# Another global order of turns for five engine queues in an eight-stage transformer kernel

**Profile.** One profiled execution on the slowest core, in us unless ns is written; L12 is line 12 of the kernel. 1 busy time (PEld: TensorE's weight loads), 2 busy tenths in 40 slices (PEclk: granted clock), 3 DMA queues, 4 the chain that ended last, 5 costly groups with the idle time before them and its releaser, 6 DMA issues.

```text
span 1332.1 us, 25943 instructions
## 1 busy us (share of the span) xinstructions
PE 1270.7 (95%) x8634; PEld 894.7 (67%) x8634; DVE 935.0 (70%) x3610; ACT 903.3 (68%) x2511; POOL 775.7 (58%) x852
## 2 busy tenths in 40 slices
PE   7799779999998999999999999999999999999997
PEld 4255356667754676777777677786787877776655
DVE  5888998867759687857667354688587678656254
ACT  6748799878675788766777666557678757765131
POOL 1898886658538576666575666436534434433435
PEclk9669999999999999999999999999999999999999
DMA  8652100110043000012200200301010002001430
GB/s 280 173 149 76 32 2 2 57 57 1 1 123 106 1 1 1 2 57 73 65 2 1 64 1 1 130 1 65 12 74 1 2 20 70 1 1 56 119 96 24
DMA packets 26373, 66.76 MB, mean 50 GB/s; under 512 B 2944, under 2 KB 7808, under 8 KB 25472
## 3 DMA queue, kind: packets, MB, share of 16 engines
q1 hardware_dynamic: 26240, 65.10, 16.4%
HBM read 61.74 MB, written 3.34 MB: 49 GB/s over the span
## 4 chain that ended last, share of the span: by engine, by line
PE 79%; DVE 9%; ACT 5%; POOL 3%; issue 2%; DMA 1%; POOLq 0%; SPq 0%; DVEq 0%; ACTq 0%
PE bank L1217 69%; PE bank L1221 10%; ACT arena L1669 3%; DVE arena L1936 2%; DVE arena L2127 2%; ACT L1669 1%; DVE stats L1939 1%; DVE stats L1950 1%; ACT bank L1669 1%; DVE arena L2193 1%; POOL arena L2499 1%; POOL stats L2490 1%; POOL arena L2567 1%; DVE arena L2191 0%; ACT X L1669 0%
## 5 line engine op out<-in xcount | busy, mean ns | idle before, releaser
L1669 ACT ACTIVATE arena<-arena 128x256 f32<-128x256 f32 (+4 forms) x804 | 355.6, 447 | 31.6 <-DVE arena L2193 14.6
L1669 ACT ACTIVATE arena<-bank 128x512 f32<-128x512 f32 (+3 forms) x358 | 194.6, 570 | 199.7 <-PE bank L1217 143.7
L1217 PE MATMUL bank<-XT,W 128*128 128x512 f32 (+1 forms) x720 | 288.3, 532 | 0.3 <-DVE arena L1936 0.2
L1217 PEld LDWEIGHTS bank<-W,arena 128*128 128x128 f32 x1888 | 229.3, 192 | 43.7 <-issue 32.4
L2514 POOL TENSOR_TENSOR arena<-arena 128x512 f32<-128x512 f32 (+2 forms) x108 | 170.7, 1594 | 139.0 <-DVE arena L1936 65.3
L1217 PE MATMUL bank<-W,arena 128*128 128x128 f32 (+1 forms) x1888 | 239.6, 277 | 4.3 <-DVE arena L2127 3.8
L1217 PE MATMUL bank<-arena 128*32 128x128 f32 (+8 forms) x2864 | 219.9, 333 | 7.4 <-DVE arena L2205 4.0
L2566 POOL TENSOR_TENSOR arena<-arena 128x256 f32<-128x256 f32 x192 | 119.5, 622 | 178.4 <-DVE arena L2199 177.6
L1217 PEld LDWEIGHTS bank<-arena 128*32 128x32 f32 (+4 forms) x2864 | 147.0, 150 | 79.3 <-issue 52.4
L2567 POOL TENSOR_TENSOR arena<-arena 128x512 f32<-128x512 f32 x192 | 200.0, 1042 | 0.0
L1221 PE MATMUL bank<-CF,arena 128*128 128x128 f32 x1312 | 183.6, 278 | 12.2 <-POOL arena L2567 7.2
(11 more groups left out here) (153 smaller groups left out, 1709.8 us busy)
## 6 DMA issues: line engine op xcount, KB each, us to landing
arena<-rws SPq DMA_DIRECT2D x44, 512.0 KB, 5.7
arena<-rep SPq DMA_DIRECT2D x62, 256.0 KB, 5.1
arena<-rws SPq DMA_DIRECT2D x8, 384.0 KB, 11.1
W<-w SPq DMA_DIRECT2D x1, 2692.0 KB, 9.4
W<-w SPq DMA_DIRECT2D x1, 2316.0 KB, 9.3
W<-w SPq DMA_DIRECT2D x1, 2124.0 KB, 9.0
XT<-wkq SPq DMA_DIRECT2D x4, 512.0 KB, 5.2
W<-w SPq DMA_DIRECT2D x1, 2005.0 KB, 15.4
```

Of the source, the lines that this page charges most:

```text
L1217: return e.matmul(o, lhsT, rhs, start=start, stop=stop, skip_group_check=True)
L1669: return e.activation(o, a, func, **kw)
```

**Starting point.**

- median of 3 runs: 1326.44 us (1324.71 to 1334.17)
- the profiled execution: 1333.95 us, span 1332.1 us
- mean granted TensorE clock: 0.97
- busy: TensorE / VectorE / ScalarE / GpSimd: 1270.7 / 935.0 / 903.3 / 775.7 us
- chain that ended last: TensorE 79%, VectorE 9%, ScalarE 5%, GpSimd 3%

**Computes.**

```python
x_dbl = jnp.einsum('bld,ed->ble', u, x_proj_w)
dt, Bm, Cm = jnp.split(x_dbl, [DT_RANK, DT_RANK + D_STATE], axis=-1)
delta = jax.nn.softplus(jnp.einsum('blr,dr->bld', dt, dt_proj_w) + dt_proj_b)
dA = jnp.exp(jnp.einsum('bld,dn->lbdn', delta, A))
dBu = jnp.einsum('bld,bln,bld->lbdn', delta, Bm, u)
def step(h, t):
    dA_t, dBu_t, c_t = t
    h = dA_t * h + dBu_t
    return (h, jnp.einsum('bdn,bn->bd', h, c_t))
```

**Change tried.** Nearly every number in `TURNS` is set anew; no step, no dependence and no instruction is added. Four durations in `PARTS` change, and these enter only the replay. The part numbers move least in stages 4 to 6 and most in stages 0 and 1 of the first three chunks. A few parts change engine: in stage 0 the products `0.hc` on VectorE go from 7, 3, 4 and 10 of 16 (chunks 0, 1, 2, 3) to 8, 4, 5 and 9.

```diff
-    ... "0.in": ("P3.58 A.68", "P.87 V2.85 A.68"), ...
+    ... "0.in": ("P3.58 A.68", "P.87 V2.95 A.68"), ...
-    ... "4.v": "P1.00 V1.25", ... "6.p": ("P.86 V.82", "P.86 A.82"),
+    ... "4.v": "P1.04 V1.47", ... "6.p": ("P.88 V1.06", "P.88 A.94"),
...
-    ("0.n", 0, 0): (11, 15, 16, 19, 26), ("0.in", 0, 0): (29, 38, 90, 104, 120), ("0.dt", 0, 0): (39, 46, 54), ("0.dr", 0, 0):
+    ("0.n", 0, 0): (11, 13, 14, 18, 21), ("0.in", 0, 0): (27, 41, 86, 102, 114), ("0.dt", 0, 0): (42, 47, 53), ("0.ln", 0, 0):
...
-        ("0.st", 0, 0): (133, 140, 167, 174, 185, 193, 203, 207, 213, 218, 227, 231, 242, 251, 257, 260)
+        ("0.st", 0, 0): (123, 131, 172, 178, 186, 192, 198, 202, 207, 215, 228, 231, 246, 250, 259, 264)
-        ("0.hc", 0, 0): (199, -154, -186, 181, -190, -211, -217, 234, 245, 238, -241, -255, -265, -259, 264, 266)
+        ("0.hc", 0, 0): (163, -190, -194, -205, -221, -217, 213, 235, 244, 255, 240, -258, -251, -262, 269, 273)
-        ("0.n", 0, 1): (14, 17, 18, 23, 52), ("0.in", 0, 1): (98, 116, 271, 275, 312)
+        ("0.n", 0, 1): (12, 15, 17, 26, 28), ("0.in", 0, 1): (97, 110, 260, 276, 331)
-        ("0.n", 0, 2): (1, 2, 3, 4, 5), ("0.in", 0, 2): (12, 20, 37, 40, 73), ("0.dt", 0, 2): (21, 25, 27)
+        ("0.n", 0, 2): (1, 2, 3, 4, 5), ("0.in", 0, 2): (8, 19, 35, 38, 77), ("0.dt", 0, 2): (22, 25, 29)
-        ("0.f", 0, PREP): (9, 13), ("0.b", 0, PREP): (22, 33), ("4.l", 0, PREP): (67, 131, 315, 196)
+        ("0.f", 0, PREP): (16, 20), ("0.b", 0, PREP): (23, 34), ("4.l", 0, PREP): (75, 141, 296, 197)
...
-    ("7.up", 7, 0): (3707, 3711, 3713, 3717, 3723, 3727, 3715, 3734, 3744, 3743, 3747, 3748, 3752, 3756, 3757, ...
+    ("7.up", 7, 0): (3696, 3710, 3713, 3711, 3722, 3727, 3732, 3737, 3744, 3751, 3755, 3756, 3717, 3738, 3758, ...
```

More of the change, by code:

```diff
@@ L377 @@
 TURNS = {
[34 rows of a table removed]
[L412 to L415, removed]
[50 rows of a table removed]
-        1875), ("1.a", 1, PREP): (61, 78, 81), ("2.t", 2, 0): (997, 1000, 1009, 1002, 1008, 1016, 1056, 1063, 1067, 1062, 1066,
[22 rows of a table removed]
-        (2062, 2067, 2073, 2078, -2080), ("3.b", 3, PREP): (392, 396), ("3.p", 3, PREP): (394, 417, 427, 433, 447, 457, 481, 491),
[34 rows of a table removed]
[34 rows of a table added]
+        (1378, 1389), ("0.e", 0, 3): (1390, 1395, 1401, 1404), ("0.w", 0, PREP): (6,), ("0.a", 0, PREP): (7, 9, 10), ("0.f", 0,
+        PREP): (16, 20), ("0.b", 0, PREP): (23, 34), ("4.l", 0, PREP): (75, 141, 296, 197), ("4.k", 0, PREP): (111,), ("4.a", 0,
+        PREP): (203, 211, 160, 170, 333, 370, 226, 239), ("4.g", 0, PREP): (222, 234, 173, 175, 373, 388, 298, 302), ("4.st", 0,
+        PREP): (281, 179, 393, 308), ("1.n", 1, 0): (383, 387), ("1.kq", 1, 0): (395, 406, 411, 410, 416, 425), ("1.r", 1, 0):
[50 rows of a table added]
+        1875), ("1.a", 1, PREP): (60, 71, 74), ("2.t", 2, 0): (996, 1002, 1007, 1004, 1009, 1019, 1054, 1061, 1065, 1062, 1066,
[22 rows of a table added]
+        (2063, 2068, 2073, 2079, -2081), ("3.p", 3, PREP): (392, 417, 435, 440, 445, 453, 495, 511), ("3.b", 3, PREP): (394, 396),
[34 rows of a table added]
@@ L524 @@
         2329), ("4.y", 4, 2): (2331,), ("4.w", 4, 2): (2333, 2336), ("f", 4, 2): (2339, 2342, 2345, 2347, -2351), ("4.qk", 4, 3):
[4 rows of a table removed]
[4 rows of a table added]
         2478, 2481, 2476, 2480, 2483, 2485, 2479, 2484, 2488, 2491, 2486, 2490, 2492, 2495, 2522, 2526, 2529, 2532, 2519, 2521,
[6 rows of a table removed]
-        (2572, 2575), ("f", 4, 3): (2577, 2579, 2581, 2583, -2585), ("load", 4, PREP): (1240,), ("4.c", 4, PREP): (1304,), ("4.b",
-        4, PREP): (1312, 1328), ("5.r", 5, 0): (1976, 1979, 1983, 1992), ("5.wt", 5, 0): (1998, 2007), ("5.up", 5, 0): (2003,
[15 rows of a table removed]
@@ L553 @@
-        ("load", 5, PREP): (1880,), ("6.qk", 6, 0): (2623, 2628, 2660, 2656, 2666, 2669, 2829, 2833, 2835, 2913, 2915, 2937, 3009,
[53 rows of a table removed]
-        3665, 3670, 3672), ("load", 6, PREP): (2587,), ("6.a", 6, PREP): (2614,), ("6.b2", 6, PREP): (2737, 2752), ("7.up", 7, 0):
[22 rows of a table removed]
[6 rows of a table added]
+        (2572, 2575), ("f", 4, 3): (2577, 2579, 2581, 2583, -2585), ("load", 4, PREP): (1242,), ("4.b", 4, PREP): (1299, 1326),
+        ("4.c", 4, PREP): (1305,), ("5.r", 5, 0): (1975, 1979, 1983, 1992), ("5.wt", 5, 0): (1998, 2007), ("ew", 5, 0): (2009,),
[15 rows of a table added]
@@ L630 @@
+        ("load", 5, PREP): (1880,), ("6.qk", 6, 0): (2621, 2628, 2660, 2668, 2673, 2676, 2826, 2832, 2835, 2902, 2916, 2938, 3008,
[53 rows of a table added]
+        3665, 3669, 3672), ("load", 6, PREP): (2587,), ("6.a", 6, PREP): (2614,), ("6.b2", 6, PREP): (2737, 2752), ("7.up", 7, 0):
[22 rows of a table added]
         7, PREP): (2920,)}
```

**Estimate beforehand.** The prediction took TensorE as the bound, nearly full from 268 us on, with gains only in the front: 1326.4 us less 5 us of scan waits gives 1321 us, range 1308 to 1332 us.

**Outcome.** New time over old: 0.9965, so close to no change.

The changed kernel takes 1324.29 us (median of 18 runs, 1316.43 to 1325.14), the kernel before 1326.26 us (median of 18, 1324.62 to 1334.7). The ratio is 0.9965, 95% interval 0.9952 to 0.9979: a small gain of 0.35%, about 4.6 us. The changed kernel's profiled execution took 1324.48 us.

A forecast was written before the change was run, and what follows sets the result against it.

The forecast's parts named there:

- Only the front can gain: TensorE is nearly always busy from 268 us on; a better front can draw on 61 us of idle and low-clock time.
- The scan of stage 0 holds TensorE: First 200 us: TensorE waits 16.2 us on the state-space scan; the new order takes back about a third, 5 us.
- Moving one product of each front chunk to VectorE: Each of the three front chunks gives VectorE one more product of state and C, 0.7 us each.
- The clock moves the sum by a few us either way: In stage 0, the clock was expected to move by a few us in either direction.
- The prediction's rival: New matmul gaps in the front hold the lower clock some 15 us more, costing about 8 us: 1334 us; no own chance.
- The PSUM banks are renamed too: The change renames PSUM banks along with moving work between queues and engines; no size was given.

**Why the prediction was right.**

The measured time, 1324.29 us, lies in the range of 1308 to 1332 us and on the forecast side; the forecast was 1321 us and a gain of 5 us, by ratio it was 4.6 us. The main cause of the measured gain is the new order of the first 293 turns, the first 110 us: with these turns alone the kernel took 1322.73 us, ratio 0.9956 (0.9938 to 0.9973), which is the whole effect. These turns without the first 26 were not run alone, but the first 26 by themselves gave a ratio of 1.0015 (0.999 to 1.0041). A turn is a part's number in the order; low-clock time is 2 x (1 - mean granted clock) x span, and a like clock means the time that a line through all executions gives at 70 us of it. Point by point:

- **Only the front can gain, since TensorE has almost no idle time and the full clock behind 268 us.** Right for the measured gain, wrong as a statement. The order from 350 us on, with the new durations, had by itself a ratio of 0.9988 (0.9965 to 1.001). But there is a second front that the prediction passed over: chunk 3's stage 0 from 350 to 470 us, where the profile of before has TensorE busy for 109.3 of 120 us at a clock of 0.94. With the order new from 350 us on alone, TensorE is busy 2.0 us longer there than in a kernel with the old order at the same clock, and the time at a like clock is 2.5 us shorter; in the changed kernel the longer busy time does not show (108.4 us).
- **The scan of stage 0 holds TensorE, and a better order takes a third of its 16.2 us of waits.** Right, and it is the term that carried the sum. The waits on the scan in the first 201 us were 16.0 to 17.3 us in the five kernels that kept the first 293 turns as they were (one of them but for the first 26), and 11.6, 11.6 and 11.9 us in the three with the new ones: 4.1 to 5.7 us less. TensorE's whole idle time in the first 110 us tells the same, 16.4 to 19.2 us against 11.4 to 12.2 us.
- **Moving one product of each front chunk to VectorE costs 0.7 us each.** This is not shown: it wasn't tried alone, and with it the order still gained.
- **The clock moves the sum by a few us either way.** Right in kind, and larger than thought, because two big terms of opposite sign hid behind a small sum. At 70 us of low-clock time the changed kernel is 11.5 us faster than before (1318.4 against 1329.9 us). But it has 79.9 us of such time instead of 65.4, and 14.5 us at 0.43 us each give back 6.2 us. The rest is 5.3 us, and the means differ by 5.4 us. The prediction's rival, 15 us more at the lower clock for 8 us of time, came true in its amount (14.5 us, 6.2 us); it failed to decide because the whole order gained twice what the prediction gave it. That the forecast of the sum was met so closely is to this extent luck. The rival's reason was wrong too: the prediction had new gaps between matmuls in mind, and the clock fell where TensorE had less idle time (13.8 instead of 18.4 us from 110 to 201 us), at first behind 25 us in which it was busy for 24.7.
- **Where the clock was lost.** The prediction looked for such a loss in the front as a whole. It lies in the stretch from 110 to 201 us, by turns 294 to 1165: the granted clock there was 0.83 in the traces of both kernels with these turns new and 0.92 to 0.96 in those of the six others. Put into the old order alone they raised low-clock time from 65.4 to 76.9 us and left the time as it was (ratio 0.9991, 0.997 to 1.0012). Taken out of the changed kernel they lowered it from 79.9 to 63.5 us, and the kernel took 1320.01 us, ratio 0.9946 (0.9927 to 0.9966), against 0.9965 (0.9952 to 0.9979) with the full change; that it is the faster of the two is likely, but the intervals overlap. So by the line this part of the change takes 5 to 6 us out at a like clock and the clock takes as much or more back.
- **The PSUM banks are renamed too.** The prediction named it without a price. With only the new durations of the replay, which leave every queue as it was and change the banks of some results, the ratio was 1.0003 (0.998 to 1.0026).

The Trainium skill, page "TensorE: Matmul & The Clock Gate", section "Terms", prices the time at a throttled clock at about that time multiplied by one minus the clock ratio, which gives, as an estimate, 0.5 us for each us at half clock. The runs here agree in size: 0.43 us by the line through all executions. That TensorE is idle for a part of the low-clock time would make it less than 0.5; this is not shown.

What stays open: which of turns 27 to 293 bring the gain, which of the 872 turns from 294 to 1165 lower the clock, and by what pattern of matmuls. The traces show where the clock was low, not why; no run set it by itself. And the slope of 0.43 is drawn from executions that differ by chance, so the 6.2 us of the clock are between 4.4 and 7.4 us by an estimate from the single kernels' own slopes (0.30 to 0.51 us for each of the 14.5 us), and the 11.5 us at a like clock shift with them, while the ratios of the kernels are measured directly.

**What to carry to other kernels.**

Read the granted clock of the profiled execution beside its time before subtracting two traces: here some 4 of the 9.5 us between the two profiled executions came from the draw, and two kernels with the very same front stood 6.3 us apart at their thousandth matmul. When a change in order moves the time little, fit the time of every execution against its low-clock time; a small sum can be two large terms, and swapping parts of the order in and out (at points where both have issued the same set of work) shows which part gains and which one gives it back. An order can then be taken in parts: the kernel with the middle left as it was gained 0.54% (0.34 to 0.73%) where the whole change gained 0.35% (0.21 to 0.48%).

**What the runs showed of the hardware.**

One program has several typical times: 1325.7, 1329.0 and 1334.2 us for the kernel before, at mean granted clocks of 0.976 or more, about 0.975, and about 0.971, with the same instructions on one core. The long one, 12 of 56 executions of the kernel before at 1333 us or more, does not appear in any of the 40 executions with the new first 293 turns (the changed kernel, these turns alone, and all but the middle), whose longest took 1325.14 us, while with only the first 26 turns new 7 of 12 took 1332.9 us or more. It does not need a new front to be absent, though: with the order new from turn 1166 on alone none of 12 took more than 1329.63 us. And more TensorE work in a stretch didn't mean a higher clock: from 110 to 201 us, 77.2 us of busy time went with a clock of 0.83 and 72.3 us with 0.96, and in the changed kernel the clock fell to 0.50 at 120 to 125 us after TensorE had been busy for 24.7 of the 25 us before.
